# First projection: order of squares and high halves, low halves on GpSimd, PSUM banks emptied one tile later

**Profiler page.** The page is one execution under the profiler, slowest core; times in us unless marked ns, Lnnn a source line. Parts: engine busy times, 40 slices in busy tenths (PEclk is TensorE's granted clock), DMA queues, the critical chain, the costliest instruction groups (busy, mean ns, idle before and its releaser), DMA issues. The chain is left out here.

```text
span 873.9 us, 21678 instructions; the slowest of 8 cores (851.6 to 873.9 us)
## 1 busy us (share of the span) xinstructions
PE 779.5 (89%) x7887; PEld 592.5 (68%) x7887; DVE 691.4 (79%) x1546; ACT 553.4 (63%) x1216; POOL 373.9 (43%) x698
## 2 busy tenths in 40 slices
PE   5878988999999989889988979999999797769996
PEld 2425545778888878578875558788888695536775
DVE  7846887899999969466694469999999696656884
ACT  2336667999999944121104269999999532547882
POOL 2900003668787724450000036688887281012540
PEclk9879999999999999899999989999999999777887
DMA  5011004988666300200005959999997201053420
GB/s 135 0 27 31 0 1 98 158 171 201 128 132 119 51 1 1 60 1 1 1 0 163 216 153 279 234 281 234 281 235 198 68 4 49 1 113 98 130 77 14
DMA packets 106475, 90.52 MB, mean 104 GB/s; under 512 B 69444, under 2 KB 88160, under 8 KB 106368
## 3 DMA queue, kind: packets, MB, share of 16 engines
q1 hardware_dynamic: 105328, 88.08, 42.5%
q10 hardware_dynamic: 1040, 1.05, 0.4%
HBM read 67.51 MB, written 0.43 MB: 78 GB/s over the span
## 5 line engine op out<-in xcount | busy, mean ns | idle before, releaser
L1640 DVE CUSTOM_DVE_ANT_0 L2a_prob<-L2a_s_ps,L_bias,NS 128x896 f32<-128x896 f32 (+6 forms) x112 | 88.4, 820 | 1.4 <-POOL L_bias L1755 0.7
L1566 PE MATMUL L2a_t_ps<-ident,L2a_prob 128*128 128x128 f32 x512 | 85.8, 280 | 2.3 <-ACT L2a_prob L1681 2.2
L1681 ACT ACTIVATE L2a_prob<-L2a_prob,L2a_ext 128x896 f32<-128x896 f32 (+6 forms) x112 | 86.3, 773 | 0.0
L1649 DVE SCALAR_TENSOR_TENSOR L2a_pT_lo<-L2a_t_ps,L2a_pT_hi 128x512 f16<-128x512 f32 x128 | 82.8, 678 | 2.5 <-ACT L2a_pT_hi L1689 2.4
L1681 ACT ACTIVATE L0a_prob<-L0a_prob,L0a_ext 128x128 f32<-128x128 f32 (+6 forms) x112 | 80.1, 726 | 0.0
L1640 DVE CUSTOM_DVE_ANT_0 L0a_prob<-L0a_s_ps,L_bias,NS 128x128 f32<-128x128 f32 (+6 forms) x112 | 78.9, 739 | 1.1 <-PE L0a_s_ps L1554 0.7
L1566 PE MATMUL L0a_t_ps<-ident,L0a_prob 128*128 128x128 f32 x448 | 75.4, 280 | 0.8 <-ACT L0a_prob L1681 0.8
L1649 DVE SCALAR_TENSOR_TENSOR L0a_pT_lo<-L0a_t_ps,L0a_pT_hi 128x512 f16<-128x512 f32 x112 | 71.6, 684 | 4.0 <-ACT L0a_pT_hi L1689 4.0
L1689 ACT ACTIVATE L2a_pT_hi<-L2a_t_ps 128x512 f16<-128x512 f32 x128 | 70.6, 588 | 2.3 <-PE L2a_t_ps L1566 0.7
L1552 PE MATMUL L2a_s_ps<-K,O 128*128 128x512 f16 (+1 forms) x192 | 61.0, 331 | 5.8 <-PEq L106 5.0
L1552 PE MATMUL L0a_s_ps<-K,O 128*128 128x512 f16 (+2 forms) x192 | 58.4, 326 | 5.3 <-DVE L0a_ext L1640 4.3
(11 more groups left out here) (527 smaller groups left out, 2734.6 us busy)
## 6 DMA issues: line engine op xcount, KB each, us to landing
L_bias<-table SPq DMA_DIRECT2D x32, 512.0 KB, 5.0
L_bias<-in_fside_16xSxS SPq DMA_DIRECT2D x16, 512.0 KB, 7.8
L_bias<-in_fside_16xSxS SPq DMA_DIRECT2D x16, 448.0 KB, 5.1
L_bias<-in_fside_16xSxS SPq DMA_DIRECT2D x16, 384.0 KB, 5.7
L_bias<-in_fside_16xSxS SPq DMA_DIRECT2D x16, 320.0 KB, 6.3
L_bias<-in_fside_16xSxS SPq DMA_DIRECT2D x16, 256.0 KB, 3.5
L_first_q<-O SPq DMA_DIRECT2D x28, 128.0 KB, 3.5
Wq<-in_L_cond_Wq SPq DMA_DIRECT2D x3, 1024.0 KB, 5.0
```

Source lines behind the costliest of these rows:

```text
L1566: last = pe.transpose(t_ps[bank][:, j * P:(j + 1) * P], prob[u % 2][:, i * P:(i + 1) * P], ident[:, :])
L1640: v.tensor_tensor_reduce(out=out, in0=score_tile(p), in1=src, scale=unscale, scalar=NS[:, u, r:r + 1], op0=ALU.add, op1=ALU.min, accum_out ...
L1649: v.scalar_tensor_tensor(out=pT_lo[slot][:, :], in0=t_ps[bank][:, :], scalar=P_SCALE, in1=pT_hi[slot][:, :], op0=ALU.mult, op1=ALU.subtrac ...
L1681: a.activation(rows, rows, ACT.Exp, bias=top, scale=-1.0, accum_out=rsum[u % 3][:, r:r + 1]).then_inc(exp_done, 1)
```

**Timings so far.**

- time, median of 3 runs: 880.8 us (867.38 to 880.94)
- profiled execution, time: 875.67 us
- profiled execution, span of the slowest core: 873.9 us
- spans of cores 0 to 3: 851.6 to 863.1 us
- spans of cores 4 to 7: 867.9 to 873.9 us
- busy: TensorE, VectorE, ScalarE, GpSimd: 89%, 79%, 63%, 43%
- stage of the query tiles (84 to 129 us), busy: TensorE, VectorE, ScalarE, GpSimd: 39.09, 38.25, 31.21, 0.00 us of 45.00
- granted TensorE clock in that stage: 0.96

**Computes.**

```python
xn = ln(x, g_norm)
q = (xn @ Wq).reshape(b, n, HEADS, DIM_HEAD).transpose(0, 2, 1, 3)
...
q = l2norm(q) * q_scale          # l2norm: t / max(norm(t), 1e-12), per head
k = l2norm(k) * k_scale
sim = jnp.einsum('bhid,bjd->bhij', q, k) * SCALE
...
attn = jax.nn.softmax(sim, axis=-1)
```

**Modification.** Squares of tile t+1 come before the high halves of tile t on ScalarE. The low halves go from VectorE to GpSimd, as a plain subtraction; so that they need no factor, the norm is divided by 256 in the root, which makes `qn` already scaled, and the null key's factor is divided by 256. GpSimd's fill of constant rows stands behind its third tile. `empty` goes from `(empty, 0)` to `(empty, -1)` on both engines.

```diff
@@ -705,9 +705,28 @@
         @block.gpsimd
         def _(pool):
 
-            for bank in range(2):
-                pool.wait_ge(emptied[bank], 1)
-            pool.memset(q2[DH:P, :, :], MASK).then_inc(ones_made, 1)
+            def low_halves(t):
+
+                pool.wait_ge(q_hi, t + 1)
+                pool.tensor_tensor(QR[:, t % 2, :, DH:P], qn[:, t % 2, :, :], QR[:, t % 2, :, 0:DH],
+                                   ALU.subtract).then_inc(q_lo, 1)
+
+            def constant_rows():
+
+                for bank in range(2):
+                    pool.wait_ge(emptied[bank], 1)
+                pool.memset(q2[DH:P, :, :], MASK).then_inc(ones_made, 1)
+
+            if cosine:
+                for t in range(3):
+                    low_halves(t)
+                pool.wait_ge(q_lo, 3)
+                constant_rows()
+                pool.wait_ge(ones_made, 1)
+                for t in range(3, NQ):
+                    low_halves(t)
+            else:
+                constant_rows()
 
         @block.vector
         def _(v):
@@ -739,6 +758,7 @@
                 v.wait_ge(null_std, 1)
                 link(v.tensor_scalar(nks[:, 2:3], nks[:, 1:2], 1e-12, None, ALU.max))
                 link(v.reciprocal(nks[:, 3:4], nks[:, 2:3]))
+                link(v.tensor_scalar(nks[:, 3:4], nks[:, 3:4], 1.0 / Q_SCALE, None, ALU.mult))
             else:
                 link(v.memset(nks[:, 3:4], -1.0))
 
@@ -793,19 +813,13 @@
             def scale(t):
 
                 v.wait_ge(nrm_ready, t + 1)
-                v.tensor_scalar(rn[:, :], nrm[:, :], 1e-12, None, ALU.max).then_inc(chain, 1)
+                v.tensor_scalar(rn[:, :], nrm[:, :], 1e-12 / Q_SCALE, None, ALU.max).then_inc(chain, 1)
                 v.wait_ge(chain, t * 2 + 1)
                 v.reciprocal(rn[:, :], rn[:, :]).then_inc(chain, 1)
                 v.wait_ge(chain, t * 2 + 2)
 
-                wait(v, q_hi, t - 1)
+                wait(v, q_lo, t - 1)
                 v.tensor_tensor(qn[:, t % 2, :, :], qs[:, t % 2, :, :], spread(rn[:, :], DH), ALU.mult).then_inc(qn_ready, 1)
-
-            def low_halves(t):
-
-                v.wait_ge(q_hi, t + 1)
-                v.scalar_tensor_tensor(out=QR[:, t % 2, :, DH:P], in0=qn[:, t % 2, :, :], scalar=Q_SCALE,
-                                       in1=QR[:, t % 2, :, 0:DH], op0=ALU.mult, op1=ALU.subtract).then_inc(q_lo, 1)
 
             def empty(t):
 
@@ -837,7 +851,7 @@
                         top_value()
                     if t == 1:
                         split_values()
-                pipelined(v, NQ, [(low_halves, 0), (norms, 1), (scale, 1), (empty, 0), (null_scores, 1), (values, 1)])
+                pipelined(v, NQ, [(norms, 1), (scale, 1), (empty, -1), (null_scores, 1), (values, 1)])
             else:
                 for j in range(PAIRS):
                     pair_low(j)
@@ -903,7 +917,7 @@
 
                 a.wait_ge(ss_ready, t + 1)
                 wait(a, qn_ready, t)
-                a.activation(nrm[:, :], ss[:, :], ACT.Sqrt).then_inc(nrm_ready, 1)
+                a.activation(nrm[:, :], ss[:, :], ACT.Sqrt, scale=1.0 / (Q_SCALE * Q_SCALE)).then_inc(nrm_ready, 1)
 
             def high_halves(t):
 
@@ -911,7 +925,7 @@
                 if t >= 2:
                     for bank in range(2):
                         a.wait_ge(turned[bank], 1 + (t - 1))
-                a.activation(QR[:, t % 2, :, 0:DH], qn[:, t % 2, :, :], ACT.Copy, scale=Q_SCALE).then_inc(q_hi, 1)
+                a.activation(QR[:, t % 2, :, 0:DH], qn[:, t % 2, :, :], ACT.Copy).then_inc(q_hi, 1)
 
             def empty(t):
 
@@ -937,7 +951,7 @@
                 take_q(0)
             place_keys()
             if cosine:
-                pipelined(a, NQ, [(high_halves, 0), (squares, 1), (roots, 1), (take_next_q, 2), (empty, 0)])
+                pipelined(a, NQ, [(squares, 1), (high_halves, 0), (roots, 1), (take_next_q, 2), (empty, -1)])
             else:
                 for j in range(PAIRS):
                     pair_high(j)
```

**After the run.** The edit cost 1.4% of the run time.

The changed kernel is slower: 880.67 us (876.66 to 884.49), beside 875.31 us for the kernel before in the same comparison. The ratio is 1.0142, with a 95% interval of 1.0087 to 1.0197, so about 12 us. The ratio compares only executions in the faster of two states that this program shows, so it is not the quotient of the two medians; it puts the kernel before at 868.3 us (880.67 / 1.0142).

The account below looks back on a forecast made before the run. ScalarE was taken to pace the first projection at 5.74 us a tile; the change closes a ring, +6 us over four products, +7 with the end of the stage. 880.8 + 7 gives 888 us, range 873 to 897.

Parts of the forecast that it names:

- this ring: First projection: product, query copy, late emptying of bank 0 and transposes become a ring of 7.2 us, 1.5 over 5.74.
- the clock: TensorE idles more in the ring; products lengthen if its granted clock falls: up to 8 us more, likelier none to 3.
- The ring's share of the sum: First projection: 1.5 us more for each of four products, tiles 4 to 7, behind waiting transposes: +6 us.
- the gain that the ring was to swallow: Squares first: 1.05 us of high halves fill ScalarE's 1.48 us wait; ScalarE and VectorE alone run at about 4.7 us a tile.
- The end of the stage: End of the first projection: low halves on GpSimd, 2.15 us each, cost only here, about 1 us once.
- The way to the other side: First projection: emptying issued early enough, ring doesn't close, 1.05 us a tile kept for about six tiles: 874 us.

**Why the prediction was right, and where its sum was off.**

**Main cause: right.** The change makes ScalarE empty PSUM bank 0 of tile t-1 only after it has copied the queries of tile t+2, which needs that tile's product; TensorE's transposes of tile t wait for that bank, and the next product stands behind the transposes. The prediction put this ring at 7.2 us a tile; the pitch, from one query copy to the next, measured 7.34, against 5.73 before, with TensorE waiting 2.45 us for the emptying in each turn. The emptying made late in the kernel before, with nothing else changed, gave the same 7.34 us, a stage (first query copy to first score matmul) of 64.6 to 65.1 us on six cores and a ratio of 1.0118; the emptying put back in the changed kernel brought the stage from about 67 to 57.3 us, with 54.4 to 55.6 before the change. That is about 10 of the 12 us; some 4 of the 10 are the lower clock that TensorE's idle time brought on.

**Forecast and time.** The prediction said +7 us, 888 us in all, within 2% of before. It measured +12 us, 1.4% slower (ratio 1.0142), and 880.67 us. The 888 started from 880.8 us for the kernel before, where the ratio puts that kernel at 868.3. So the start was about 12 us too high and the step 5 us too small, and it is luck that the two errors partly cancelled. The direction and the cause don't hang on that.

**The term that was mis-sized: the clock.** The prediction allowed "none to 3" us, at most 8, for products lengthened by a lower granted clock, and put none of it in the sum. It measured 4.25 us on core 0: in two turns the product took about 5.4 us in place of 3.65 (and the transposes of one 1.87 in place of 1.05), after TensorE had stood idle, with a mean granted clock of 0.71 to 0.73 in those stretches. With ten matmuls on zeros ahead of the transposes of tiles 1 to 5 and nothing else changed, the ring's pitches were 7.33 or 7.34 us throughout on three cores and the stage fell to 63.1 us. This agrees with the Trainium skill, "TensorE: Matmul & The Clock Gate", section "What's actually happening": a gate lets through 1.2 or 2.4 GHz by how busy the engine has been, and activity releases the throttle.

**The ring's share of the sum: nearly right.** Four tiles at +1.5 us were forecast, +6; it measured +6.4 on core 0.

**The step that failed: the gain that the ring was to swallow, 4.7 us a tile.** The prediction held that the squares ahead of the high halves let ScalarE and VectorE run at 4.7 us a tile, and that the low halves on GpSimd, 2.15 us and so well inside a tile's time, cost only at the end. The 2.15 us held (2.13). But with nothing undone except the late emptying, the pitch was 6.08 to 6.16 us, longer than the 5.73 of before: low halves, transposes, emptying, squares and high halves lie on a ring of 6.08 us. With the squares back behind the high halves as well, and the low halves still on GpSimd, it was 5.54. So the ring needs both: the new order puts the squares between the emptying and the high halves that GpSimd waits for. What the new order would do with the low halves left on VectorE no run shows.

**What GpSimd's low halves cost.** With them alone changed, the stage took 2 to 3 us more than before. In the changed kernel they don't lengthen the steady pitch, which is 7.34 us with them or without. Still its stage took 66.6 to 67.4 us, where late emptying alone took 64.6 to 65.1. About 1.2 of these 2 us are in the third pitch, 7.15 us in place of 5.94, in which a subtraction of VectorE began beside GpSimd's and took 2.56 us in place of 0.69. Another 0.6 are at the end of the stage, and the rest lies in turns at the lower clock, which differ from core to core.

**The end of the stage.** +1 us was forecast for the low halves, and +1.9 came, from 13.6 to 15.5 us between the last query copy and the first score. The low halves on GpSimd alone made it 14.7, which is the 1 us forecast for them. But late emptying alone made it 14.9 us on two cores at a granted clock of 1.00 there (15.5 or 15.6 on four at 0.90, where TensorE's matmuls on zeros took 5.30 us in place of 3.62), and in the changed kernel the transposes there again wait 2.45 us for bank 0. So at the full clock about 1.3 of the 1.9 us are the emptying's, which the forecast left out of this term, and 0.6 come with the rest of the change. It doesn't vanish with the emptying put back either: it was then 16.2 to 16.3 us, with the last transposes waiting for GpSimd.

**The way to the other side.** The prediction named 874 us if the emptying were issued early enough for the ring not to close. With it ahead of the query copy, tiles did pass at 5.24 us, but only every other one. In one of the others TensorE waited 1.56 us for VectorE's emptying of bank 1, behind a `tensor_scalar` that took 1.71 us beside GpSimd in place of 0.17, and the ratio was 1.0028, no gain.

**What to carry to other kernels.**

Before a buffer is freed one step later, write down each engine's order and look for a way round: if the engine that frees it first takes something that another engine makes only after the buffer is free, the overlap is gone, and the time of a step is the sum around that ring, here 4.12 us to the query copy, 1.17 to the emptying, 1.16 to the transposes and 0.89 to the next product, 7.34 together. A stage that leaves TensorE idle costs twice, in the wait and in the slower matmuls behind it, so size the second too. And an engine that is slower but idle is free only if its piece lies on no ring: follow the piece once around, in the new order of every engine, before calling it hidden.

**What the runs showed of the hardware.**

VectorE's operations can wait for GpSimd. In the changed kernel, on cores 0 to 5, the `tensor_scalar` of 128x16 took 1.64 to 1.72 us wherever it began while GpSimd's subtraction ran, and ended within 0.04 us of it (108.51 + 1.71 = 110.22, and 108.06 + 2.13 = 110.19); elsewhere it took 0.17. A `tensor_tensor` of 128x512 with two inputs took 2.56 us in place of 0.69. Timeline of core 0 (the pairs stand apart in time):

```profile
90.04 2.56 DVE L806 TENSOR_TENSOR V<-L0p_v_scaled,V 128x512 f16<-128x512 f32 x1
...
108.06 2.13 POOL L711 TENSOR_TENSOR L0p_xT_k<-L0p_qn,L0p_xT_k 128x1024 f16<-128x1024 f32 x1 [5.98 <-ACT L0p_xT_k L928]
...
108.51 1.71 DVE L816 TENSOR_SCALAR L0p_rn<-L0p_nrm 128x16 f32<-128x16 f32 x1 [0.28 <-ACT L0p_nrm L920]
```

The one that began first was not the one that waited. With only the emptying put back, on core 1, the `tensor_tensor` began at 90.01 us, ahead of GpSimd's subtraction at 90.33, and took its usual 0.69 us, and GpSimd's took 2.36 in place of 2.12:

```profile
90.01 0.69 DVE L806 TENSOR_TENSOR V<-L0p_v_scaled,V 128x512 f16<-128x512 f32 x1
...
90.33 2.36 POOL L711 TENSOR_TENSOR L0p_xT_k<-L0p_qn,L0p_xT_k 128x1024 f16<-128x1024 f32 x1 [4.13 <-ACT L0p_xT_k L928]
```

A `tensor_reduce` of 128x1024, with one input, was not held at all. Timeline of the kernel with only the low halves on GpSimd, core 3:

```profile
103.55 2.13 POOL L711 TENSOR_TENSOR L0p_xT_k<-L0p_qn,L0p_xT_k 128x1024 f16<-128x1024 f32 x1 [3.01 <-ACT L0p_xT_k L928]
...
104.38 1.22 DVE L811 TENSOR_REDUCE L0p_ss<-L0p_sq 128x16 f32<-128x1024 f32 x1 [1.30 <-ACT L0p_sq L914]
...
105.89 0.17 DVE L816 TENSOR_SCALAR L0p_rn<-L0p_nrm 128x16 f32<-128x16 f32 x1 [0.28 <-ACT L0p_nrm L920]
```

The reduction ran inside GpSimd's 103.55 to 105.68 and took its usual 1.22 us; the `tensor_scalar`, begun after it, its usual 0.17. The Trainium skill says in "GPSIMD Engine Reference", section "8. Key points", that GpSimd shares its interfaces to SBUF with VectorE and contends with VectorE instructions that have two SBUF inputs or run in a two-port mode. The traces agree as far as they go: the two-input operation and the `tensor_scalar` were held and the reduction not; which mode the `tensor_scalar` ran in no row here shows.
